# A decoder of twelve blocks on one core: context means taken in the retention stage, and two cross attentions that begin in another order

## The chip, the core and the metric

The kernel runs on one core of a Trainium2 chip. It is one program with one launch. The metric is the device time of that launch in microseconds (us). Timed three times, the kernel before took 3797.38, 3803.58 and 3805.42 us; the median is 3803.58 us.

## The reference

The model is a decoder of four layers with three blocks each (self attention or a relative of it, cross attention, feed-forward). Each block is a residual step on `x`, which has 16 batches of 100 tokens and 256 features, all in f32:

```
x = x + block(layernorm(x), ...)          # twelve times
```

The cross attentions read a context `ctx_1024` of 16 batches, 361 positions and 256 features. Three of the twelve blocks matter here. The first is L0_xattn, whose reference multiplies the token features and the mean of the context over its 361 positions, side by side, with one weight and adds a bias; the mean is the same for all 100 tokens of a batch:

```
L0_xattn: out = concat(x, mean over 361 positions of context, repeated for each token) @ W.T + b
```

The other two are L1_xattn and L3_xattn, attentions with 16 heads of 64 features. L1_xattn has biases on all four projections and a mask over the positions, L3_xattn has neither:

```
q = x @ Wq ; k = context @ Wk ; v = context @ Wv         # 256 -> 1024 = 16 heads x 64
out = softmax(q k^T / 8) v  for each head ; out @ Wo     # 1024 -> 256
```

The block ahead of L0_xattn is L0_attn, a retention (linear attention with decay, a group norm and a gate).

## The kernel before

Each block is a stage. At its end TensorE, ScalarE, VectorE and GpSimd drain and raise a semaphore, and no engine, SyncE's DMA queue included, begins the next stage before all four have. So nothing of a stage, not even its weights' loads, starts ahead of the end of the stage before. Within a stage the order on each engine is written out by hand: each engine has its own function (`tensor`, `scalar`, `vector`, `gpsimd`, `sync`), and semaphores tie them. Two rings of PSUM tiles pass work from TensorE to the others: `one` (four single banks) and `two` (two pairs). TensorE claims the next bank in turn and waits until the engine that reads it has freed it.

The layer norm of the next block runs inside the present stage, batch by batch (`k.nxt`), in groups of four batches (`GB`). For the last group the transposes to feature-major `xnT` run at the beginning of the next stage (`tensor_rest`, `scalar_rest`, `vector_rest`).

In the retention stage a loop over n runs through the batches with a skew: at step n TensorE projects batch n, applies the output weight to batch n-4 (`out`), transposes the gated heads of batch n-3 (`oT`) and multiplies the decayed scores of batch n-1. ScalarE copies the projections out, does its share of the next norm for batch n-4 (`k.nxt.scalar`), then copies half of `oT` for batch n-3; VectorE copies the other half. TensorE's `out` needs both halves.

In the stage of L0_xattn (`context_linear`) SyncE loads the weight, the bias and, through a ring of four tiles, the context of each of the 16 batches; VectorE sums each over its positions, scales the sums, and spreads them over 100 columns. TensorE waits for the whole spread tile before its first product, and then does four products for each batch.

`wide_attention` is the stage of L1_xattn and of L3_xattn. A unit is a pair of heads of one batch, 8 to a batch, 128 in all. Products with the keys' and values' weights are done in a split form: weight and context are each parted into a rounded high part (written by ScalarE) and a low rest (VectorE subtracts), and three products stand for one. The two weights are loaded whole into the tiles `values0` and `values1`, which later hold the values. Ahead of the first scores, the loop's steps n = -8 to -1 do, by `ahead`, the values of batch 0 (six pieces), the queries of units 0 to 3 and the keys of units 0 to 2, and part the context of batch 1. ScalarE writes the high part of queries and keys from PSUM and VectorE the low part, which frees the bank. VectorE also makes the mask's additive row `hide` within `context` (L1_xattn only), for which it waits for the mask's load.

## Time and profile before

| | us |
|---|---|
| median of three timed runs | 3803.58 |
| the profiled execution, its own time | 3802.45 |
| its span, first to last instruction | 3801.1 |
| PE busy | 3043.1 (80%) |
| DVE (VectorE) busy | 2043.5 (54%) |
| ACT (ScalarE) busy | 1342.7 (35%) |
| POOL (GpSimd) busy | 648.6 (17%) |
| mean granted clock of TensorE | 0.892 of 2.4 GHz |

Busy is the time in which an engine had an instruction running; as matmuls are pipelined, a busy PE is not a PE at its peak. PEld is TensorE's weight load, which overlaps PE. The stage of L0_xattn opens at 379.25 us of the span, that of L1_xattn at 853.9 us and that of L3_xattn at 3085.7 us.

### The profile page before, as it was taken

What the parts mean: (1) busy time and instruction counts of PE and PEld (TensorE: products, weight loads), DVE (VectorE), ACT (ScalarE), POOL (GpSimd) and SP (SyncE); (2) the same over time, 40 slices, a digit from 0 to 9 for tenths busy, and PEclk for the clock granted to TensorE, in tenths of its full rate; (3) what the DMA queues carried; (4) which work ended last, traced back from release to release, by engine and by line L of the source; (5) the groups of instructions that cost most, each with busy time, mean ns of one, the idle gap of its engine ahead of it and who ended that gap; (6) DMA issues with size and microseconds to landing.
All of it is one profiled execution on the core that took longest, in us unless ns stands there. A gap on an engine that the chain in (4) does not pass through costs nothing.

```text
span 3801.1 us, 67999 instructions
## 1 busy us (share of the span) xinstructions
PE 3043.1 (80%) x27044; PEld 2408.4 (63%) x27044; DVE 2043.5 (54%) x4881; ACT 1342.7 (35%) x3077; POOL 648.6 (17%) x512
## 2 busy tenths in 40 slices
PE   5998576887999997598688886945864869999996
PEld 3666465556888886355566674635862558788884
DVE  4567503555666666622476774552435655555554
ACT  1111022224444454411344442213531235555552
POOL 1333012001232322000000000032003003222232
PEclk9999688988999998698898887967986989999998
DMA  3000483001000000100100000032311010000000
GB/s 87 1 1 1 144 283 107 6 3 68 14 10 14 10 10 24 37 3 0 30 18 13 17 6 12 2 101 78 116 41 41 2 57 13 9 13 9 9 5 26
DMA packets 94295, 136.95 MB, mean 36 GB/s; under 512 B 15042, under 2 KB 72330, under 8 KB 93856
## 3 DMA queue, kind: packets, MB, share of 16 engines
q1 hardware_dynamic: 87840, 124.65, 10.4%
q0 software_dynamic: 6144, 7.96, 0.7%
q8 instruction: 219, 3.59, 0.4%
q14 instruction: 92, 0.75, 0.1%
HBM read 116.44 MB, written 18.02 MB: 35 GB/s over the span
## 4 chain that ended last, share of the span: by engine, by line
PE 62%; issue 13%; DVE 12%; ACT 5%; POOL 4%; DMA 3%; POOLq 1%; SPq 1%; ACTq 0%; DVEq 0%
PE bank L394 42%; PE bank L1628 4%; PE scores L1602 3%; PE scores L1225 3%; PE bank L1614 2%; PE bank L2023 2%; DVE neg_max L1278 1%; PE scores L1214 1%; PE bank L1254 1%; POOL L_expert_in L914 1%; POOL gathered L933 1%; DVE o L628 1%; PE scores L1991 1%; PE bank L1237 1%; POOL o L663 1%
## 5 line engine op out<-in xcount | busy, mean ns | idle before, releaser
L1876 POOL TENSOR_TENSOR probs<-probs,softmax_small 100x722 f32<-100x722 f32 x256 | 353.0, 1400 | 886.6 <-DVE softmax_small L1812 886.6
L394 PE MATMUL bank<-Wv_hi,context_hi_lo 128*128 128x512 f32 (+3 forms) x960 | 321.7, 383 | 44.5 <-DVE context_hi_lo L1748 35.4
L394 PE MATMUL bank<-context_hi_lo,Wk_hi 128*128 128x362 f32 x1152 | 316.5, 356 | 3.7 <-DVE probsT L2172 3.7
L252 POOL TENSOR_TENSOR rstd<-rstd,minus_half 100x4 f32<-100x4 f32 x56 | 58.1, 1037 | 1328.9 <-DVE rstd L234 1328.5
L394 PEld LDWEIGHTS bank<-context_hi_lo,Wk_hi 128*128 128x128 f32 x1152 | 200.3, 189 | 44.4 <-DVE probsT L2172 4.7
L394 PEld LDWEIGHTS bank<-Wv_hi,context_hi_lo 128*128 128x128 f32 (+1 forms) x960 | 174.3, 186 | 81.9 <-issue 51.1
L1614 PE MATMUL bank<-ident,probs 100*128 100x100 f32 (+1 forms) x1536 | 173.0, 257 | 23.2 <-DVE kT L1771 12.6
L394 PE MATMUL bank<-context_hi_lo,Wk_lo 128*128 128x362 f32 x576 | 188.9, 328 | 0.0
L1614 PEld LDWEIGHTS bank<-ident,probs 100*128 100x128 f32 (+1 forms) x1536 | 158.3, 152 | 47.5 <-DVE kT L1771 16.0
L322 PE MATMUL bank<-ident,xn 100*128 100x100 f32 x384 | 58.1, 312 | 161.5 <-ACT xn L259 95.7
L1717 ACT ACTIVATE probs<-probs,softmax_small 100x361 f32<-100x361 f32 x256 | 150.6, 591 | 101.5 <-DVE softmax_small L1801 101.5
L394 PE MATMUL bank<-Wv_lo,context_hi_lo 128*128 128x512 f32 (+3 forms) x480 | 181.0, 377 | 0.0
L1717 ACT ACTIVATE probs<-scores,softmax_small 100x361 f32<-100x361 f32 x256 | 141.7, 562 | 98.3 <-DVE softmax_small L1806 98.3
L1628 PE MATMUL bank<-probsT,values 128*64 128x100 f32 (+1 forms) x3072 | 161.6, 253 | 14.4 <-DVE probsT L1819 12.5
L1628 PEld LDWEIGHTS bank<-probsT,values 128*64 128x64 f32 (+1 forms) x3072 | 137.2, 137 | 47.4 <-issue 24.4
L1267 ACT ACTIVATE probsT<-scores 100x800 f32<-100x800 f32 (+2 forms) x90 | 79.4, 883 | 246.5 <-PE scores L1225 246.5
L1278 DVE TENSOR_REDUCE neg_max<-scores 100x8 f32<-100x800 f32 (+2 forms) x90 | 94.3, 1048 | 121.7 <-PE scores L1225 121.1
L1602 PE MATMUL scores<-kT,qT 64*100 64x362 f32 x1536 | 158.5, 338 | 0.0
L322 PEld LDWEIGHTS bank<-ident,xn 100*128 100x128 f32 x384 | 47.5, 179 | 174.7 <-ACT xn L259 102.1
L2089 ACT ACTIVATE probs<-scores,neg_max 100x361 f32<-100x361 f32 x256 | 123.8, 565 | 96.8 <-DVE neg_max L2164 96.8
L259 ACT ACTIVATE xn<-x,rstd 100x256 f32<-100x256 f32 x96 | 52.6, 596 | 297.1 <-DVE rstd L241 297.1
L1726 ACT ACTIVATE probsT<-bank 105x200 f32<-105x200 f32 x256 | 84.7, 339 | 205.7 <-PE bank L1614 205.5
(391 smaller groups left out, 7208.7 us busy)
## 6 DMA issues: line engine op xcount, KB each, us to landing
w<-in_L_ffn_W SPq DMA_DIRECT2D x32, 1024.0 KB, 10.1
contextT<-in_ctxT SPq DMA_DIRECT2D x64, 361.0 KB, 3.0
w<-in_L_ffn_moe_w SPq DMA_DIRECT2D x16, 1024.0 KB, 9.8
...
```

What stands on the lines that cost most here:

```text
L322: ins = pe.transpose(bank.t[:, j * T:(j + 1) * T], k.xn[0:T, g * GB + j, c * P:(c + 1) * P], k.ident[0:T, 0:T])
L394: ins = pe.matmul(out, lhsT, rhs, start=(i == 0), stop=(i == len(pairs) - 1))
L1225: last[turned] = pe.matmul(self.scores_of(slot.t, n)[:, j, e * n:(e + 1) * n], fixed, moving, start=self.mask is None, stop=self.mask is N ...
L1267: act.activation(self.pT[step % 3][0:n, :, 0:n].rearrange("p (j e) t -> p j e t", e=2), self.scores_of(self.two.tile(("scoresT", step)), n ...
L1278: dve.tensor_reduce(self.top[step % 2][0:n, self.HD:2 * P - self.HD].rearrange("p (e x) -> p x e", e=2) [:, 0::self.STRIP, :], self.scores ...
L1602: ins = pe.matmul(slot.t[0:T, i, 0:S2 + 1], q[turn % QRING][rows, x, cols], kT[n % KRING][rows, y, :], start=(step == 0), stop=(step == 2))
L1614: ins = pe.transpose(bank.t[0:kn, (2 * j + i) * T:(2 * j + i + 1) * T], probs[n % 4][0:T, i, k0:k0 + kn], k.ident[0:T, 0:T])
L1628: ins = pe.matmul(bank.t[i * HD:(i + 1) * HD, 0:T], v[b % 2][0:kn, kc, (2 * u + i) * HD:(2 * u + i + 1) * HD], pT[n % 2][0:kn, kc, i, :], ...
L1717: ins = act.activation(p[0:T, i, :], source[:, i, :], ACT.Exp, bias=sm[0:T, 1, i:i + 1], scale=-1.0 if masked else 1.0, accum_out=sm[0:T, ...
L1726: act.activation(pT[n % 2][0:kn, KC - 1], one.tile(key)[0:kn, 0:2 * T].rearrange("p (i t) -> p i t", t=T), ACT.Copy).then_inc(one.free(key ...
L1876: pool.tensor_tensor(p, p, inv.unsqueeze(2).broadcast_to([T, 2, S2]), ALU.mult).then_inc(normalised.tick(), 1)
L2089: ins = act.activation(probs[n % 4][0:T, i, :], S[0:T, i, 0:S2], ACT.Exp, bias=top[n % 4][0:T, i:i + 1], scale=1.0)
```

## The change

The change has two parts.

First, the context's means move. The retention stage gets two context tiles; its SyncE function loads the 16 contexts one after another behind the stage's weights, each from the third on once the mean of the batch two before is done. Behind its share of the next norm at each step n >= 4, ScalarE runs two ACTIVATEs (one for each half of the features) that copy 361 columns scaled by 1/361 and accumulate the sum; from the second on, each waits for the one before it. In `context_linear` the loads, the 16 sums and the scaling are gone, the spreading is cut in four, and TensorE waits for the quarter that it needs.

Second, `wide_attention` begins in another order. SyncE issues the keys' weight first, then the context of batch 0, the biases `bk` and `bq`, then the weights of queries and values, and the output weight after them; the first mask's load comes behind all of these. The parting of each weight is done in halves of 512 columns, the first half of the keys' weight ahead of the context. What `ahead` did ahead of the first scores is now done by `first`, in the order: keys of units 0 to 2, queries of units 0 to 3, the six pieces of values, the parting of context 1. TensorE waits with each product for the part of the weight that it reads.

```diff
@@ -103,6 +103,7 @@
+        self.context_mean, self.context_summed = sb("context_mean", [P, DC * B]), self.flag("context_summed")
...
+        ctx, ctx_copy = s.ring("contextT", 2, [P, DC, S2]), s.sb("context_copy", [P, S2])
+        ctx_loaded = [s.flag(f"mean_context_loaded{i}", 16) for i in range(2)]
...
+            for b in range(B):
+                if b >= 2:
+                    nc.sync.wait_ge(*k.context_summed.at(DC * (b - 1)))
+                nc.sync.dma_start(ctx[b % 2][:], k.A["ctxT"][b]).then_inc(ctx_loaded[b % 2].tick(), 16)
...
+            def context_mean(b):
+                act.wait_ge(*ctx_loaded[b % 2].at(b // 2 + 1))
+                for c in range(DC):
+                    if b or c:
+                        act.wait_ge(*k.context_summed.now())
+                    act.activation(ctx_copy[:], ctx[b % 2][:, c, :], ACT.Copy, scale=1.0 / S2,
+                                   accum_out=k.context_mean[:, b * DC + c:b * DC + c + 1]
+                                   ).then_inc(k.context_summed.tick(), 1)
...
                     k.nxt.scalar(n - 4)
+                    context_mean(n - 4)
                 if 3 <= n < B + 3:
...
-        mean = s.sb("context_mean", [P, DC * B])
-        spread = s.sb("context_mean_spread", [P, DC * B, T])
-        ctx = s.ring("contextT", 4, [P, DC, S2])
-        ctx_loaded = [s.loaded() for _ in ctx]
-        summed, spread_done = s.flag("context_summed"), s.flag("mean_spread")
+        spread, spread_done = s.sb("context_mean_spread", [P, DC * B, T]), s.flag("mean_spread")
         one = Turns(k.singles)
-
-        def sync():
-            for b in range(B):
-                if b >= 4:
-                    nc.sync.wait_ge(*summed.at(b - 3))
-                nc.sync.dma_start(ctx[b % 4][:], k.A["ctxT"][b]).then_inc(ctx_loaded[b % 4].tick(), 16)
...
             k.cur.tensor_rest(one)
             pe.wait_ge(*w_loaded.at(1))
-            pe.wait_ge(*spread_done.at(1))
             for b in range(B):
                 bank = one.claim(pe, ("out", b))
+                if b % GB == 0:
+                    pe.wait_ge(*spread_done.at(b // GB + 1))
...
-            for b in range(B):
-                dve.wait_ge(*ctx_loaded[b % 4].at(b // 4 + 1))
-                dve.tensor_reduce(mean[:, b * DC:(b + 1) * DC], ctx[b % 4][:], AX.X, ALU.add).then_inc(summed.tick(), 1)
-            dve.wait_ge(*summed.at(B))
-            dve.tensor_scalar(mean[:], mean[:], 1.0 / S2, None, ALU.mult).then_inc(k.dve_step.tick(), 1)
-            dve.wait_ge(*k.dve_step.now())
-            dve.tensor_copy(spread[:], mean[:].unsqueeze(2).broadcast_to([P, DC * B, T])).then_inc(spread_done.tick(), 1)
+            for g in range(NG):
+                part = slice(g * GB * DC, (g + 1) * GB * DC)
+                dve.tensor_copy(spread[:, part, :], k.context_mean[:, part].unsqueeze(2).broadcast_to([P, GB * DC, T])
+                                ).then_inc(spread_done.tick(), 1)
...
-        wq, wq_loaded = s.weight(tag + "_Wq")
-        wo, wo_loaded = s.weight(tag + "_Wo")
         wk, wv = ([s.sb(f"W{n}_{part}", [P, DC, FEAT], F32R) for part in ("hi", "lo")] for n in "kv")
-        if biased:
-            bq, bq_loaded = s.plain(tag + "_bq")
-            bk, bk_loaded = s.plain(tag + "_bk")
-            bv, bv_loaded = s.row(tag + "_bv", P)
-            bo, bo_loaded = s.row(tag + "_bo")
...
+        sp.dma_start(v[0][:, 0:DC, :], k.A[tag + "_Wk"].rearrange("(c p) n -> p c n", p=P)
+                     ).then_inc(whole_loaded[0].tick(), 16)
+        sp.dma_start(ctx[:], k.A["ctxT"][0]).then_inc(ctx_loaded.tick(), 16)
+        if biased:
+            bk, bk_loaded = s.plain(tag + "_bk")
+            bq, bq_loaded = s.plain(tag + "_bq")
+        wq, wq_loaded = s.weight(tag + "_Wq")
+        sp.dma_start(v[1][:, 0:DC, :], k.A[tag + "_Wv"].rearrange("(c p) n -> p c n", p=P)
+                     ).then_inc(whole_loaded[1].tick(), 16)
+        if biased:
+            bv, bv_loaded = s.row(tag + "_bv", P)
+            bo, bo_loaded = s.row(tag + "_bo")
+        wo, wo_loaded = s.weight(tag + "_Wo")
...
+        def first(queries, keys, values, context):
+
+            for m in range(3):
+                keys(0, m)
+            for m in range(4):
+                queries(0, m)
+            for i, piece in enumerate(PIECES):
+                values(0, *piece, i)
+            context(1)
...
+                if b == 0 and m == 0:
+                    pe.wait_ge(*ctx_lo.at(1))
+                if b == 0 and m % (FC // 2) == 0:
+                    pe.wait_ge(*w_lo.at(m // (FC // 2) + 1))
...
+                if b == 0 and i < 2:
+                    pe.wait_ge(*w_lo.at(3 + i))
...
             k.cur.tensor_rest(one)
-            pe.wait_ge(*wq_loaded.at(1))
-            pe.wait_ge(*w_lo.at(2))
             pe.wait_ge(*pad_set.at(2))
-            for n in range(-UNITS, N + 6, 2):
+            first(queries, keys, values, lambda b: None)
+            for n in range(0, N + 6, 2):
                 for i in range(2):
...
-            for i, (hi, lo) in enumerate((wk, wv)):
+            def weight(i, lo):
                 act.wait_ge(*whole_loaded[i].at(1))
-                act.activation(hi[:], v[i][:, 0:DC, :], ACT.Copy).then_inc(w_hi.tick(), 1)
+                act.activation((wk, wv)[i][0][:, :, lo:lo + BANK], v[i][:, 0:DC, lo:lo + BANK], ACT.Copy
+                               ).then_inc(w_hi.tick(), 1)
+
+            k.cur.scalar_rest()
+            weight(0, 0)
             context(0)
-            k.cur.scalar_rest()
-            for n in range(-UNITS, N + 6, 2):
+            weight(0, BANK)
+            weight(1, 0)
+            weight(1, BANK)
+            first(queries, keys, values, context)
+            for n in range(0, N + 6, 2):
...
-            for i, (hi, lo) in enumerate((wk, wv)):
-                dve.wait_ge(*w_hi.at(i + 1))
-                dve.tensor_tensor(lo[:], v[i][:, 0:DC, :], hi[:].bitcast(F32), ALU.subtract).then_inc(w_lo.tick(), 1)
+            def weight(i, lo):
+                hi, rest = (w[:, :, lo:lo + BANK] for w in (wk, wv)[i])
+                dve.wait_ge(*w_hi.at(2 * i + lo // BANK + 1))
+                dve.tensor_tensor(rest, v[i][:, 0:DC, lo:lo + BANK], hi.bitcast(F32), ALU.subtract
+                                  ).then_inc(w_lo.tick(), 1)
+
             for tile in parts:
                 dve.memset(tile[:, :, :, S2:].bitcast(F32), 0.0).then_inc(pad_set.tick(), 1)
+            k.cur.vector_rest()
+            weight(0, 0)
             context(0)
-            k.cur.vector_rest()
-            for n in range(-UNITS, N + 6, 2):
+            weight(0, BANK)
+            weight(1, 0)
+            weight(1, BANK)
+            first(queries, keys, values, context)
+            for n in range(0, N + 6, 2):
```

The orders below are those on three engines. A row's x2 or x8 counts neighbouring instructions that read alike.

TensorE at the opening of L1_xattn before, from its last rows of the stage ahead (`headsT`, `ident,xn` are transposes; `Wk_hi` products are keys, `Wv_hi` values, `L_xattn_Wq` queries):

```order
L1364 MATMUL bank<-ident,headsT_134 100x128 x2
L322 MATMUL bank<-ident,xn 128x100 x8
L394 MATMUL bank<-Wv_hi,context_hi_lo_146 128x512
L394 MATMUL bank<-Wv_lo,context_hi_lo_146 128x512
L394 MATMUL bank<-Wv_hi,context_hi_lo_146 128x512 x2
...
L394 MATMUL bank<-xnT,L_xattn_Wq 128x400 x2
...
L394 MATMUL bank<-context_hi_lo_146,Wk_hi 128x362 x2
```

and with the change:

```order
L1369 MATMUL bank<-ident,headsT_132 100x128 x2
L323 MATMUL bank<-ident,xn 128x100 x8
L395 MATMUL bank<-context_hi_lo_138,Wk_hi 128x362 x2
L395 MATMUL bank<-context_hi_lo_138,Wk_lo 128x362
...
L395 MATMUL bank<-xnT,L_xattn_Wq 128x400 x8
L395 MATMUL bank<-Wv_hi,context_hi_lo_138 128x512
```

The values, queries and keys that were mixed now stand in blocks, keys first; the number of products is the same.

VectorE at the same place before (`context_hi_lo` is the low part of the context, `hide` the mask's row):

```order
L1842 TENSOR_TENSOR Wk_lo<-values_162,Wk_hi 128x2048
L1842 TENSOR_TENSOR Wv_lo<-values_163,Wv_hi 128x2048
L1844 MEMSET context_hi_lo_146 128x4
L1844 MEMSET context_hi_lo_147 128x4
L1748 TENSOR_TENSOR context_hi_lo_146<-contextT,context_hi_lo_146 128x2x361
L1754 TENSOR_SCALAR hide_179<-mask_177 100x361
L341 COPY xnT<-bank 128x400
L1787 TENSOR_TENSOR values_162<-bank,L_xattn_bv 128x512 x2
L1761 SCALAR_TENSOR_TENSOR qT_148<-bank,L_xattn_bq,qT_148 128x400
```

and with the change:

```order
L342 COPY xnT<-bank 128x400
L1877 TENSOR_TENSOR Wk_lo<-values_154,Wk_hi 128x2x512
L1782 TENSOR_TENSOR context_hi_lo_138<-contextT,context_hi_lo_138 128x2x361
L1788 TENSOR_SCALAR hide_171<-mask_169 100x361
L1877 TENSOR_TENSOR Wk_lo<-values_154,Wk_hi 128x2x512
L1877 TENSOR_TENSOR Wv_lo<-values_155,Wv_hi 128x2x512 x2
L1805 SCALAR_TENSOR_TENSOR kT_150<-bank,L_xattn_bk,kT_150 128x362
L1805 SCALAR_TENSOR_TENSOR kT_151<-bank,L_xattn_bk,kT_151 128x362
L1805 SCALAR_TENSOR_TENSOR kT_152<-bank,L_xattn_bk,kT_152 128x362
L1795 SCALAR_TENSOR_TENSOR qT_140<-bank,L_xattn_bq,qT_140 128x400
```

`hide`, which needs the mask, now stands between the first half of the keys' weight and the rest of the weights, and the copies that free TensorE's banks stand behind all of them.

ScalarE at the end of the retention stage with the change (`xn` is the next norm, `xnT` its transpose, `oT` the heads' transpose; before, the same rows stood there without the four `context_copy` rows):

```order
L260 ACTIVATE xn<-x,rstd 100x256 x2
L528 ACTIVATE context_copy,context_mean<-contextT_35 128x361 x2
L564 ACTIVATE oT_25<-bank 128x400
L333 ACTIVATE xnT<-bank 128x400
L528 ACTIVATE context_copy,context_mean<-contextT_36 128x361 x2
L564 ACTIVATE oT_24<-bank 128x400
L528 ACTIVATE context_copy,context_mean<-contextT_35 128x361 x2
L564 ACTIVATE oT_25<-bank 128x400
L260 ACTIVATE xn<-x,rstd 100x256 x2
L528 ACTIVATE context_copy,context_mean<-contextT_36 128x361 x2
L333 ACTIVATE xnT<-bank 128x400
```

Each pair of means stands behind the norm's row and ahead of the `oT` copy of its step, and the last pair stands behind the stage's last norm.

## Rows read from the trace of the kernel before

**Rows 1.** Windows: busy us and instructions by engine, clock, DMA share, GB/s.
```profile
30.00:379.20 349.20, 307.33 (x1568) 217.80 (x1568) 214.55 (x619) 62.59 (x115) 110.56 (x69) 0.95 0.01 3
379.20:407.20 28.00, 1.58 (x8) 1.29 (x8) 17.02 (x20) 0.51 (x1) 0.00 (x0) 0.50 0.73 234
853.90:874.20 20.30, 1.58 (x8) 1.29 (x8) 5.54 (x6) 4.91 (x4) 0.00 (x0) 0.50 0.73 258
874.20:893.70 19.50, 19.46 (x72) 14.44 (x72) 9.48 (x16) 4.78 (x8) 0.00 (x0) 0.85 0.16 42
3085.60:3103.90 18.30, 1.58 (x8) 1.29 (x8) 5.50 (x6) 4.92 (x5) 0.00 (x0) 0.50 0.69 249
```

**Rows 2.** Chain of waits, 360 to 425 us: start, us, what.
```profile
379.25 3.40 DMA L_xattn_WT<-in_L_xattn_WT
382.65 24.64 issue
407.29 11.31 PE bank L394 x40
```

**Rows 3.** Timeline, 366 to 425 us: start, us, engine, operation [idle before <-releaser].
```profile
378.10 1.10 ACT L259 ACTIVATE xn<-x,rstd 100x256 f32<-100x256 f32 x2 [7.19 <-DVE rstd L241]
...
380.98 0.57 DVE L341 COPY xnT<-bank 128x400 f32<-128x400 f32 x1 [2.27 <-PE bank L322]
...
386.64 3.60 DVE L710 TENSOR_REDUCE context_mean<-contextT 128x2 f32<-128x722 f32 x4 [5.09 <-DMA contextT<-in_ctxT]
...
405.36 1.83 DVE L714 COPY context_mean_spread<-context_mean 128x3200 f32<-128x3200 f32 x1
```

**Rows 4.** Timeline of the retention stage, around ScalarE's copies of `oT`.
```profile
203.32 0.51 ACT L547 ACTIVATE oT<-bank 128x400 f32<-128x400 f32 x1 [2.94 <-PE bank L495]
...
218.89 1.10 ACT L259 ACTIVATE xn<-x,rstd 100x256 f32<-100x256 f32 x2 [6.00 <-DVE rstd L241]
...
219.90 0.48 ACT L547 ACTIVATE oT<-bank 128x400 f32<-128x400 f32 x1
...
355.50 6.41 PE L394 MATMUL bank<-L_Wo,oT 128*100 128x256 f32 x16 [7.33 <-ACT oT L547]
...
364.17 0.41 DVE L599 TENSOR_TENSOR x<-x,bank 100x256 f32<-100x256 f32 x1
```

**Rows 5.** Timeline of L1_xattn: one ACTIVATE that accumulates, and its read-out.
```profile
895.50 0.60 ACT L1717 ACTIVATE probs<-probs,softmax_small 100x361 f32<-100x361 f32 x1 [2.53 <-DVE softmax_small L1801]
...
896.00 0.19 ACT L1717 ACTIVATION_READ_ACCUMULATOR probs<-probs,softmax_small 100x1 f32 x1
```

**Rows 6.** Chain of waits at the openings of L1_xattn and L3_xattn.
```profile
857.50 11.49 DMA values<-in_L_xattn_Wv
...
3087.23 11.50 DMA values<-in_L_xattn_Wv
...
3103.98 19.18 PE bank L394 x70
```

**Rows 7.** Timeline, opening of L1_xattn.
```profile
859.20 0.44 SPq L1563 DMA_DIRECT2D mask<-in_mask  x1
866.51 1.91 ACT L1731 ACTIVATE Wk_hi<-values 128x2048 fp32r<-128x2048 f32 x1 [12.66 <-DMA values<-in_L_xattn_Wk]
868.52 2.29 DVE L1842 TENSOR_TENSOR Wk_lo<-values,Wk_hi 128x2048 fp32r<-128x2048 f32 x1 [15.16 <-ACT Wk_hi L1731]
...
873.18 0.90 DVE L1748 TENSOR_TENSOR context_hi_lo<-contextT,context_hi_lo 128x722 fp32r<-128x722 f32 x1
...
874.00 0.34 DVE L1754 TENSOR_SCALAR hide<-mask 100x361 f32<-100x361 uint8 x1
```

**Rows 8.** Timeline of TensorE in the retention stage: query products behind a pause.
```profile
244.60 2.67 PE L394 MATMUL bank<-xnT,L_Wq 128*128 128x400 f32 x4 [4.44 <-DVE rotary_parts L568]
...
249.08 1.51 PE L394 MATMUL bank<-xnT,L_Wq 128*128 128x400 f32 x4
250.43 1.51 PE L394 MATMUL bank<-xnT,L_Wq_half_swapped 128*128 128x400 f32 x4
```

15 lines of the change are left out of this document (8 added, 7 removed).

## The prediction

> **What bounds the kernel now.** I read the windows of the stretches that the change touches first, then the chain of waits through them, then the timeline for the instruction that each engine waits for.
>
> The windows [rows 1] show two kinds of stretch. In the retention stage TensorE is busy 307 of 349 us and ScalarE only 63, so ScalarE has room in sum; what counts is where it has it. At three stage openings TensorE is busy 1.58 us (eight transposes) of 28.0, 20.3 and 18.3 us, while the DMA engines are at 69 to 73% and 234 to 258 GB/s. Those 66.6 us are what the change works on. From the opening's end to the first scores of L1_xattn TensorE is busy 19.46 of 19.50 us: that part is bound by its own work, at a mean clock of 0.85.
>
> The chain shows why the openings are long. In the stage of L0_xattn the weight lands 3.40 us after its issue, at 382.65, and TensorE's first product starts at 407.29, 24.64 us later, with no releaser named [rows 2]. The timeline names it: VectorE sums contexts as they land, the first at 386.64, and spreads at 405.36 [rows 3]. In L1_xattn and L3_xattn the chain runs over the load of the values' weight, the last of the large loads [rows 6], then ScalarE's parting (1.91 us), VectorE's (2.29) and the context's (0.90) [rows 7].
>
> **L0_xattn.** All loads and sums leave. What is left ahead of the first product is the weight (at 382.65) and the first quarter of the spreading. VectorE ends its copy of `xnT` at 381.55 and a quarter of the 1.83 us spread takes about 0.5 [rows 3], so it is done at 382.1, ahead of the weight. The first product starts at 382.7 in place of 407.3: -24.6 us. The other three quarters (1.5 us) run beside the first batch's products, which are slow there. VectorE also needs the bias, whose landing no row shows; it was issued ahead of the contexts, the first of which had landed by 386.64, so at worst it costs 2 to 3 us. I take nothing, and -22 as the other end.
>
> **Retention.** Added are 32 ACTIVATEs and 16 loads of 361 KB in some 350 us. The loads are nothing beside what the DMA engines can do (share 0.01 there), and the first two stand behind the stage's weights. An accumulating ACTIVATE over 361 columns takes 0.60 us and its read-out another 0.19, starting 0.10 ahead of the end [rows 5]: 0.69, and since the second waits for the first, 1.4 us for a pair. Without the pointer operands of that row it may be 1.2. The sum over 16 batches is 22 us of ScalarE. Three kinds of place:
> - Most steps: ScalarE sat idle 2.94 us before its `oT` copy, waiting for TensorE's transposes [rows 4]. The pair fits in. Cost 0.
> - Steps with a norm group (n = 8, 12, 16): the norm ends at 220.0 and the `oT` copy follows at once at 219.90 [rows 4]. Here the copy comes 1.4 us late. TensorE needs that bank again some 1.4 us after the copy, so I count 0.2 us for each of two. At n = 16 TensorE did wait for this copy (7.33 us, then it starts at 355.50), but its 16 products end at 361.9 and VectorE comes to add them only at 364.17 [rows 4], 2.3 us later. Cost 0. Together +0.4, at worst +3.
> - The last step: the pair for batch 15 stands behind the stage's last norm, which ends at 379.2 and opens the next stage [rows 3]. Nothing covers it: +1.4 us, though ScalarE had been idle 7.19 us just before.
>
> The page "ScalarE: Activation LUTs" of the Trainium skill (section "What ACT_TABLE_LOAD costs") gives an ACTIVATE with immediate scale and bias 186 ns + 0.833 ns for each column, an estimate of 0.49 us for 361; by it a pair would take 1.2 us and the last step cost 0.2 us less.
>
> **Opening of L3_xattn.** The keys' weight is now the first load. 512 KB took 3.40 us [rows 2]. A further MB takes 2.5 us: the keys' weight let ScalarE begin at 866.51, the next MB was there at 857.50 + 11.49 = 868.99 [rows 6, 7]. So 1 MB lands 4.65 us after the opening, at 3090.3 (opening 3085.7). Then half a weight on ScalarE (1.05), half on VectorE (1.2), the context's low part (0.90), and 0.2 of hand-over: TensorE starts at 3093.6 in place of 3103.98 [rows 6]. The 0.36 MB of context lands 0.9 us behind the weight, while ScalarE is at the first half. The values' weight has 3.36 MB up to its own end: 3.40 + 2.86 x 2.5 = 10.55, so 3096.2; VectorE has its last half parted at about 3099.7 and frees the first keys' bank at 3100.3. TensorE has by then three keys and one query to do: the stretch of 19.5 us at 0.85 is 16.6 us of work at full clock; queries step at 1.35 us [rows 8], four are 5.4; the other 11.2 I part by columns (18 products of 362, 36 of 512) into 2.9 for the keys and 8.3 for the values. Keys and one query are 4.25 at full clock, 8.5 at half, which lasts to 3102. So no stall, and all of the shift stays: -10.4. The parting of context 1 now stands right ahead of the first maxima and delays the first softmax by some 1.6 us; TensorE has other products to do in the meantime, I take 0.3. Sum -10.1 (ends -8 and -11).
>
> **Opening of L1_xattn.** The same up to TensorE's start: 853.9 + 4.65 + 1.05 + 1.2 + 0.9 + 0.2 = 861.9 in place of 874.2. But VectorE now waits for the mask within `context`, ahead of three halves of weights and of every copy that frees a bank. The mask's load stands behind the same 5 MB as before. In the trace it was issued at 859.20, and `hide` ran at 874.00 without a wait [rows 7]; between these any landing is possible. The nearest row is the load ahead of it, at 868.99; with the context's 0.36 MB that makes 870.0, which I take. Then `hide` 0.34, three halves at 1.2, one keys' copy at 0.6: the first bank is free at 874.6. TensorE has four banks and has filled them (keys 0 to 2, query 0) by about 870.4, so it stands for 4 us. A pause of 4.44 us left it at the lower clock level: the first product after it took 2.67 us, later ones 1.51 [rows 8]. What is left is 16.6 - 4.25 = 12.35, with as much slow clock as the old stretch had (0.15 of 19.5 = 2.9): 874.6 + 15.2 = 889.8 against 893.7. Gain 3.9, less 0.2 for the first softmax: -3.7. With the mask at 874.0 the gain is 0; with the mask in time it is 12.3.
>
> The page "DMA: Bandwidth & Descriptors" (section "Queues, rings and completion order") says that descriptors are taken in ring order on each DMA engine but that "completion is **not FIFO per issuing engine**". By ring order the mask is as late as I take it, by the second half it may be earlier. No row here settles it; that is the first rival.
>
> **The sum.** Against the profiled execution (3802.45; span 3801.1): -24.6 + 0.4 + 1.4 - 10.1 - 3.7 = -36.6, so 3765.8. The median of the timed runs is 1.1 above the profiled one, so I predict 3766.
>
> **Rivals.**
> - *The mask is there early.* VectorE never waits, and L1_xattn gains 12.1 in place of 3.7: 3766 - 8.4 = 3758. For it: the load is small, and nothing in the rows says that it came after the context. Against: all its 5 MB of predecessors are in the same queue. Chance 0.13.
> - *The openings' gain is given back.* The late first softmax and the late mask row push VectorE's work into the loop, and both openings together bring nothing: 3766 + 13.8 = 3780. Against: TensorE is what sets the pace of that stretch [rows 1]. Chance 0.07.
> - *The means stand on the path in every step.* If VectorE's and TensorE's slack ahead of `oT` is not there, 1.4 us comes on top in 14 more steps: 3766 + 19.6 = 3785. Against: the 2.94 us. Chance 0.05.
> - *Slower: the means also cost TensorE its clock.* If ScalarE's pair makes TensorE pause in each step so that it drops to the lower level, each drop costs what [rows 8] show: two products took 4.48 us (244.60 to 249.08) where 2.7 would do, 1.8 us. 16 x (1.4 + 1.8) = 51 us of cost against 38.4 of gain: about 3815. It decides from 2.4 us a step. Chance 0.02; the 4.44 us pause that brought such a drop is far longer than 1.4 us.
>
> **How the numbers follow.** The forecast has 0.73, with its own range from the bounds: 3760 to 3773. The mask rival reaches down to 3756; 3777 at the top takes in part of the second. What is left outside is 3780 and above, and some of the timing scatter (3797 to 3805 for the same kernel): range 3756 to 3777. A difference under 0.2% (7.6 us) could not be told from no change. All cases but the last are faster by more; leaving 0.02 for what I have not seen: faster 0.96, same 0.02, slower 0.02.
>
> **What would show it.** In the stage of L0_xattn the first product should start about 3.4 us after the opening, and ScalarE should run two ACTIVATEs after its last norm in the retention stage with the next stage opening behind them. ScalarE's `oT` copies should come after an idle of 1.5 us in most steps. In L3_xattn TensorE should start some 8 us after the opening and have its scores 19.5 us later. In L1_xattn it should start at the same distance, stop after one query for about 4 us, and go on when VectorE has copied the first key; VectorE should show a wait for the mask's load before `hide`. The prediction is wrong if that wait is absent or much longer, if the weight of keys takes over 6 us as a lone load, or if TensorE's idle time in the retention stage grows by more than some us.

## The result, and the profile after

The changed kernel takes 3765.51 us, the median of four runs from 3763.74 to 3768.56. The kernel before, run beside it, took 3800.48 (3796.51 to 3805.42, four runs). The ratio is 0.9908, interval 0.9894 to 0.9921: 35 us less. The forecast was 3766, with 36.6 us less than the profiled execution before. The profiled execution after took 3768.56 us with a span of 3767.2.

First the busy times of after, from its page.

```profile
PE 3038.3 (81%) x27044; PEld 2403.4 (64%) x27044; DVE 2029.3 (54%) x4871; ACT 1355.0 (36%) x3145; POOL 656.8 (17%) x512
```

TensorE is busy 5 us less of 3767, ScalarE 12 us more, VectorE 14 us less. That says that some work changed hands, and nothing of the 35 us. Those show in the windows, cut as in [rows 1]: length, then busy us (instructions) of PE, PEld, DVE, ACT and POOL, then TensorE's granted clock, DMA share and GB/s.

```profile
30.00:380.10 350.10, 306.80 (x1568) 217.29 (x1568) 214.66 (x619) 79.04 (x179) 110.50 (x68) 0.95 0.06 20
380.20:383.80 3.60, 1.55 (x8) 1.25 (x8) 1.94 (x4) 0.50 (x1) 0.00 (x0) 0.50 0.52 174
825.40:833.50 8.10, 1.58 (x8) 1.29 (x9) 2.70 (x5) 3.28 (x4) 0.00 (x0) 0.50 0.85 324
833.50:861.80 28.30, 22.48 (x70) 16.08 (x70) 11.16 (x16) 6.49 (x10) 0.00 (x0) 0.79 0.31 107
3062.60:3070.60 8.00, 1.58 (x8) 1.29 (x8) 2.72 (x6) 3.21 (x4) 0.00 (x0) 0.50 0.88 325
```

The three openings in which TensorE does nothing but eight transposes are 3.6, 8.1 and 8.0 us long; they were 28.0, 20.3 and 18.3. The fourth row is the stretch from the first key product to the first scores of L1_xattn: 28.3 us with TensorE busy 22.5. In [rows 1] it was busy for the whole of its 19.5. The 12.2 us that the opening lost are mostly back in there.

**The opening of L0_xattn.** The timeline of after around the end of the retention stage (start, us, engine, line, operation, and in brackets the idle time before it and its releaser).

```profile
377.87 1.09 ACT L260 ACTIVATE xn<-x,rstd 100x256 f32<-100x256 f32 x2 [7.20 <-DVE rstd L242]
378.86 0.49 ACT L528 ACTIVATE context_copy<-contextT 128x361 f32<-128x361 f32 x1
379.25 0.19 ACT L528 ACTIVATION_READ_ACCUMULATOR context_copy<-contextT 128x1 f32 x1
379.47 0.51 ACT L528 ACTIVATE context_copy<-contextT 128x361 f32<-128x361 f32 x1
379.88 0.19 ACT L528 ACTIVATION_READ_ACCUMULATOR context_copy<-contextT 128x1 f32 x1
380.13 0.38 SPq L177 DMA_DIRECT2D L_xattn_WT<-in_L_xattn_WT  x1
...
382.35 2.02 DVE L718 COPY context_mean_spread<-context_mean 128x800 f32<-128x800 f32 x4
383.83 2.03 PE L395 MATMUL bank<-L_xattn_WT,xnT 128*100 128x256 f32 x4 [2.08 <-DMA L_xattn_WT<-in_L_xattn_WT]
```

Two things are to be seen. TensorE's first product now waits for the weight and for nothing else, 3.70 us after the opening at 380.13; before it was 28.04 (379.25 to 407.29, [rows 2]). And the last pair of means stands bare between the last norm and the opening: from the norm's start to the opening it is 2.26 us, before 1.15 [rows 2, 3].

**The opening of L1_xattn**, which begins at 825.37.

```profile
830.13 1.06 ACT L1758 ACTIVATE Wk_hi<-values 128x1024 fp32r<-128x1024 f32 x1 [3.21 <-DMA values<-in_L_xattn_Wk]
...
833.52 0.94 PE L395 MATMUL bank<-context_hi_lo,Wk_hi 128*128 128x362 f32 x2 [6.54 <-DVE context_hi_lo L1782]
...
836.25 2.01 ACT L1758 ACTIVATE Wv_hi<-values 128x1024 fp32r<-128x1024 f32 x2 [3.34 <-DMA values<-in_L_xattn_Wv]
...
838.91 1.50 PE L395 MATMUL bank<-xnT,L_xattn_Wq 128*128 128x400 f32 x4
...
841.90 0.35 DVE L1788 TENSOR_SCALAR hide<-mask 100x361 f32<-100x361 uint8 x1 [8.63 <-DMA mask<-in_mask]
...
845.57 1.59 DVE L1805 SCALAR_TENSOR_TENSOR kT<-bank,L_xattn_bk,kT 128x362 fp32r<-128x362 f32 x3
846.21 0.50 PEld L395 LDWEIGHTS bank<-xnT,L_xattn_Wq 128*128 128x128 f32 x2 [6.44 <-DVE kT L1805]
846.21 7.32 PE L395 MATMUL bank<-xnT,L_xattn_Wq 128*128 128x400 f32 x12 [5.80 <-DVE kT L1805]
...
861.82 1.24 PE L1630 MATMUL scores<-kT,qT 64*100 64x362 f32 x12
```

TensorE starts 8.15 us after the opening, does three keys and one query, and stands 5.80 us. What it waits for is VectorE's first copy of a key, and the row that holds VectorE back stands three rows higher: `hide`, 8.63 us idle, released by the mask's load at +16.5. The twelve query products behind the pause take 7.32 us. In L3_xattn, which has no mask, the same rows read:

```profile
3070.82 0.94 PE L395 MATMUL bank<-context_hi_lo,Wk_hi 128*128 128x362 f32 x2 [6.62 <-DVE context_hi_lo L1782]
...
3077.37 4.30 PE L395 MATMUL bank<-xnT,L_xattn_Wq 128*128 128x400 f32 x12 [0.38 <-DVE kT L1808]
```

The pause is 0.38 us and the twelve products take 4.30. L3_xattn opened at 3062.58 and has its first scores at 3089.96.

**Where the 35 us are.** The lengths of all stages, measured from SyncE's first issue in each, for this and the later kernels (us; one profiled execution each; the last one, mix, only up to the first issue of the output's store, so that some 9.5 us behind it are missing in every row). The change touches four stages: retention, L0_xattn and the two named wide.

```
               reten- L0_   ffn0   latent wide1  qffn   conv   narrow MoE    relat. wide3  mix
               tion   xattn               L1                                        L3
before         379.25 67.07 214.89 192.70 649.66 101.52 248.52 437.97 604.83 189.26 646.20 59.65
before again   378.36 66.74 215.29 187.89 647.16 101.53 248.78 441.11 604.96 186.22 646.16 59.56
after          380.13 42.40 215.23 187.61 644.67 100.44 248.75 441.16 611.33 190.86 636.09 59.12
after again    376.86 42.42 214.98 192.52 644.24 100.80 251.03 441.29 604.93 187.09 636.27 59.10
means only     377.49 42.43 214.87 187.94 647.32 101.49 248.66 438.04 604.59 190.79 645.45 59.43
openings only  380.85 67.21 215.21 187.82 644.62 101.86 247.52 437.69 612.65 188.49 636.48 59.31
mask early     376.56 42.93 214.69 186.39 639.66 101.47 248.14 437.98 615.55 188.89 636.14 59.63
hide late      378.05 43.07 215.22 192.76 635.94 101.45 248.67 441.14 604.58 191.78 638.18 59.34
PE filled      376.81 43.03 214.97 186.27 643.29 101.86 247.43 441.26 612.04 193.91 636.12 59.06
mean ahead     375.82 43.02 215.14 192.87 647.16 100.41 248.64 441.13 604.66 191.87 638.04 59.29
best           378.43 42.80 214.71 186.49 636.10 101.54 248.08 441.36 612.03 190.88 638.34 59.30
halved         381.87 42.96 214.80 186.55 636.38 101.85 247.73 441.05 604.50 191.48 634.65 59.45
mask early 128 376.27 42.91 214.91 186.37 639.96 101.87 247.59 441.11 604.70 190.61 636.32 59.09
means thrice   388.01 41.84 214.12 187.83 644.80 101.85 247.68 440.94 604.54 191.80 638.29 59.24
```

From before to after the touched stages change by +0.9, -24.7, -5.0 and -10.1: -38.9 in all. The other eight give back 5.2 of them, though not a line of these stages differs. The table speaks against an effect of the change: latent is 186.3 to 187.9 or 192.5 to 192.9 in any kernel, narrow about 438 or 441, the mixture of experts (MoE) 604.5 to 605.0 or 611 to 616, and latent is short and long in two executions of before as in two of after. These stages come in lengths of their own from one execution to the next. Two pairs of windows, over latent and over the mixture of experts, of before:

```profile
661.20:853.90 192.70, 155.19 (x2540) 110.51 (x2540) 108.61 (x228) 52.36 (x86) 4.03 (x4) 0.90 0.03 8
2291.60:2896.40 604.80, 388.10 (x3496) 322.64 (x3496) 273.69 (x547) 178.19 (x257) 94.30 (x92) 0.79 0.19 59
```

and of after:

```profile
637.80:825.40 187.60, 148.58 (x2540) 105.47 (x2541) 108.64 (x228) 52.30 (x86) 4.04 (x4) 0.95 0.03 8
2260.40:2871.70 611.30, 387.12 (x3496) 321.89 (x3496) 273.79 (x547) 177.84 (x257) 102.17 (x92) 0.78 0.19 58
```

The 5.1 us of latent go with TensorE's granted clock (0.90 against 0.95, 6.6 us of PE busy time); the 6.5 of the mixture of experts go with 7.9 us more on GpSimd. Which is cause and which effect is not shown. So single runs of one kernel differ by 5 to 10 us for reasons outside the change, and in what follows a step is read from the distance between two rows of its own stage, the whole kernel's time only beside it.

The touched stages scatter too. Behind their first scores the wide stages last either 608.2 to 608.8 us or 609.7 to 610.3 in all executions but one (611.2), with the old opening and with the new one. That is why L1_xattn's stage is 5.0 us shorter from before to after while its first scores come only 3.3 us sooner. From the opening to these scores L1_xattn has 39.8, 38.8 and 38.7 us in the three executions with the old opening, and 34.7 to 36.5 in the five with the new one and the mask's wait; L3_xattn has 36.7 to 37.4 and, `halved` aside, 27.4 to 28.1. The retention stage, with one and the same code, is 375.8, 378.4 and 381.9 in the three kernels below that take the means ahead of the norm.

### The profile page after: what moved, and what is told of

Its sections match the earlier page's. It is cut to its first block, busy times and chain, and to the rows that moved or that the text cites. A ratio compares the mean times of both kernels' runs of the same rounds, so it can differ in the third digit from the quotient of the medians.

```text
span 3767.2 us, 68081 instructions
## 1 busy us (share of the span) xinstructions
PE 3038.3 (81%) x27044; PEld 2403.4 (64%) x27044; DVE 2029.3 (54%) x4871; ACT 1355.0 (36%) x3145; POOL 656.8 (17%) x512
## 4 chain that ended last, share of the span: by engine, by line
PE 60%; issue 13%; DVE 13%; ACT 5%; POOL 4%; DMA 3%; POOLq 1%; SPq 1%; ACTq 0%; DVEq 0%
PE bank L395 40%; PE bank L1656 4%; PE scores L1630 3%; PE scores L1230 3%; PE bank L1642 2%; PE bank L2065 2%; DVE neg_max L1283 1%; PE scores L1219 1%; PE bank L1259 1%; DVE o L645 1%; POOL L_expert_in L919 1%; POOL o L680 1%; PE scores L2033 1%; POOL gathered L938 1%; POOL gn_small L676 1%
## 5 line engine op out<-in xcount | busy, mean ns | idle before, releaser
L1642 PEld LDWEIGHTS bank<-ident,probs 100*128 100x128 f32 (+1 forms) x1536 | 157.2, 151 | 47.1 <-DVE kT L1805 16.1
```

What stands on the lines that cost most here:

```text
L1642: ins = pe.transpose(bank.t[0:kn, (2 * j + i) * T:(2 * j + i + 1) * T], probs[n % 4][0:T, i, k0:k0 + kn], k.ident[0:T, 0:T])
```

## The experiments

### The two kernels again, and each half alone

`before_again` and `after_again` are the two kernels unchanged. `means_only` has the change but for `wide_attention`; `openings_only` has the new `wide_attention` alone.

```diff
 # means_only: wide_attention as before, all else as after
 # openings_only: wide_attention as after, all else as before
```

Expected of `means_only`: 

> The changed retention and L0_xattn stages with the wide attentions as before. Theory: 24.6 us less in L0_xattn, 1.1 more at the end of the retention stage, nothing in the openings: 3800.5 - 23.5 = about 3777. Rival (the openings give more than the profile of after shows, 3 us each from the loop behind them): 3781 or more here, since the means would then account for less.

Expected of `openings_only`: 

> The changed beginning of the wide attentions with the means as before. Theory: 3.3 us less in L1_xattn's opening and 10.1 in L3_xattn's: 3800.5 - 13.4 = about 3787, and VectorE again waits some 8 us for the mask in L1_xattn. Rival (the gain of the openings is given back in the loops): 3795 or more.

Expected of the repeats: 

> The kernel before, profiled once more, so that each stage's length can be compared with itself. Theory (sum of the stages that the change touches, the rest scatters): stages that the change does not touch differ between two profiles of one kernel by as much as they did between before and after, the latent attention (before 192.7 us, after 187.6) and the MoE stage (604.8 and 611.3) by 3 to 7 us; the stages of retention (379.3), L0_xattn (67.1) and the openings of L1_xattn (39.8 to the first scores) and L3_xattn (37.4) repeat within 1 us. Rival (the change itself shifts the untouched stages): all twelve stages repeat within 1 us of the first profile of before.

 

> The changed kernel, profiled once more. Theory: L0_xattn 42.4, opening of L1_xattn 36.4 to its first scores, L3_xattn 636.1 repeat within 1 us, while latent attention, narrow attention and MoE stage move by some us against the first profile of after (187.6, 441.2, 611.3). Rival: these three repeat too, and the change costs about 5 us outside the places it touches.

Measured: `means_only` 3775.94 (3769.43 to 3790.99, seven runs), ratio 0.994 (0.9923 to 0.9958), or -16 to -29 us with -23 in the middle. `openings_only` 3788.78 (3780.82 to 3799.10, ten runs), ratio 0.9965 (0.9952 to 0.9978), or -8 to -18 with -13 in the middle. The repeats, single runs, took 3794.65 and 3762.31; in `after_again` the distance from L1_xattn's opening to its scores is 35.97 us (36.45 in after), in L3_xattn 27.49 (27.38). Two things came otherwise than expected of the repeats: the mixture of experts repeated in before (604.8 and 605.0), where latent moved by 4.8 us and narrow by 3.1, and the retention stage, which was expected to repeat within 1 us, moved by 0.9 in before but by 3.3 in after.

The halves add up within their intervals: 23 + 13 = 36 against 35 for both. The stages say it more sharply. In `means_only` L0_xattn's stage is 42.43 us as in after, and both wide stages have their old lengths; in `openings_only` it is the other way round. The mask's wait is in the second half as well:

```profile
867.38 0.35 DVE L1783 TENSOR_SCALAR hide<-mask 100x361 f32<-100x361 uint8 x1 [7.91 <-DMA mask<-in_mask]
```

### Is it the mask that costs L1_xattn its gain?

Two ways of taking the wait away. `mask_early` issues the first mask's load right behind the first context. `hide_late` keeps the order of the loads and makes the row `hide` behind the first products' copies.

```diff
 # mask_early
         sp.dma_start(ctx[:], k.A["ctxT"][0]).then_inc(ctx_loaded.tick(), 16)
+        if masked:
+            sp.dma_start(mask[0][0:T, :], k.A["mask"][0:1, 0:S2].broadcast_to([T, S2])
+                         ).then_inc(mask_loaded[0].tick(), 16)
...
-                if masked:
+                if masked and b >= 1:
 # hide_late
...
+                if masked and b >= 1:
+                    hide_row(b)
+
+            def hide_row(b):
                 if masked:
                     dve.wait_ge(*mask_loaded[b % 2].at(b // 2 + 1))
...
-            first(queries, keys, values, context)
+            first(queries, keys, values, lambda b: None)
+            hide_row(0)
+            context(1)
```

Expected of `mask_early`: 

> The changed kernel with the first mask's load issued right behind the first context in L1_xattn, in place of behind all weights. Theory (VectorE's wait for the mask's load is what stops TensorE after its first four products): no wait ahead of hide, TensorE does not pause, first scores 28 us after the opening in place of 36.4, the stage 636 us in place of 644.5: 3765.5 - 8.4 = about 3757. Rival (TensorE would stop anyway, for the values' weight or for banks): 3763 or more, with the first scores at 34 us or later.

Expected of `hide_late`: 

> The changed kernel with the loads in its own order, but VectorE makes the first hide row behind the first keys, queries and values instead of within the parting of the first context. Theory (it is where VectorE waits, not how the loads queue): the same gain as from the early load, first scores about 28 us after the opening, about 3757. Rival (the queue's order delays something else that TensorE needs, and the early load mends that): no gain here, 3765.

Measured: `mask_early` 3759.08 (3757.84 to 3763.80, four runs), ratio 0.9893 (0.9876 to 0.9910). `hide_late` 3756.69 (3749.32 to 3762.14, four runs), ratio 0.9878 (0.9857 to 0.9900). First `hide_late`, whose stage opens at 829.10:

```profile
837.41 0.94 PE L395 MATMUL bank<-context_hi_lo,Wk_hi 128*128 128x362 f32 x2 [6.69 <-DVE context_hi_lo L1782]
...
840.14 2.01 ACT L1758 ACTIVATE Wv_hi<-values 128x1024 fp32r<-128x1024 f32 x2 [3.34 <-DMA values<-in_L_xattn_Wv]
...
844.15 4.30 PE L395 MATMUL bank<-xnT,L_xattn_Wq 128*128 128x400 f32 x12 [0.36 <-DVE kT L1809]
...
856.74 1.24 PE L1630 MATMUL scores<-kT,qT 64*100 64x362 f32 x12
...
857.45 0.34 DVE L1792 TENSOR_SCALAR hide<-mask 100x361 f32<-100x361 uint8 x1
```

The pause is 0.36 us, the twelve products take 4.30 as in L3_xattn, and the scores come 27.64 us after the opening, 8.8 us sooner than in after (36.45) and 12.2 sooner than before (39.8). The row `hide` waits for nothing. The stage is 635.9 us against 644.7. Nothing but the place of the row changed in this kernel (context 1 is parted behind it as before), so the mask's wait is what took 8 to 9 us of the gain.

`mask_early`, whose stage opens at 820.57:

```profile
828.72 0.34 DVE L1791 TENSOR_SCALAR hide<-mask 100x361 f32<-100x361 uint8 x1
...
833.96 2.00 ACT L1761 ACTIVATE Wv_hi<-values 128x1024 fp32r<-128x1024 f32 x2 [5.58 <-DMA values<-in_L_xattn_Wv]
835.05 2.36 DVE L1880 TENSOR_TENSOR Wv_lo<-values,Wv_hi 128x1024 fp32r<-128x1024 f32 x2 [4.86 <-ACT Wv_hi L1761]
...
837.97 4.30 PE L395 MATMUL bank<-xnT,L_xattn_Wq 128*128 128x400 f32 x12 [2.55 <-DVE kT L1808]
```

The mask's wait is gone, yet TensorE pauses 2.55 us and the scores stand at +30.0 where 28 was forecast. What VectorE comes to last is now the values' weight: ScalarE gets it at +13.4, in `hide_late` at +11.0. A load of 35 KB has put back a load of 1 MB behind it by 2.4 us (the other executions with the mask's load last have +10.9 to +11.4, `halved` aside).

### What does the small load do to the large ones?

`mask_early_128` writes the early mask to all 128 partitions of the tile in place of 100.

```diff
-            sp.dma_start(mask[0][0:T, :], k.A["mask"][0:1, 0:S2].broadcast_to([T, S2])
+            sp.dma_start(mask[0][:], k.A["mask"][0:1, 0:S2].broadcast_to([P, S2])
```

Expected: 

> The kernel with the mask's load behind the first context, this load made 128 rows high in place of 100. With 100 rows the values' weight was ready for VectorE 14.4 us after the opening, with the mask's load at the end of the queue 12.1. Theory (100 rows go to fewer DMA engines, which then hold up their share of the large loads behind): with 128 rows it is there at 12.5 or earlier. Rival (361-byte rows are slow as such): still 14 us or more.

Measured: one run of 3753.12 us; the values' weight at ScalarE at 833.97, +13.5, the pause 2.83 us, the scores at +30.1. Nothing moved: 128 rows are as bad as 100. If the number of rows decides over how many DMA engines a load is spread, as the expectation supposed, that is not the cause; how these rows were spread no row here shows. The windows show a part of it. Of `mask_early_128` (opening 820.46), from 3.5 us behind the opening on:

```profile
824.00:825.00 1.00, 0.00 (x0) 0.00 (x0) 0.00 (x0) 0.00 (x0) 0.00 (x0) 0.50 0.98 396
825.00:827.20 2.20, 0.00 (x0) 0.00 (x0) 0.65 (x1) 1.74 (x3) 0.00 (x0) 0.50 0.53 158
827.20:829.00 1.80, 0.15 (x1) 0.19 (x2) 1.80 (x4) 0.96 (x2) 0.00 (x0) 0.50 0.91 334
829.00:834.00 5.00, 5.00 (x20) 4.85 (x21) 0.98 (x1) 0.03 (x1) 0.00 (x0) 0.63 1.02 417
```

and of `hide_late` (opening 829.10), where the mask comes last:

```profile
832.60:834.00 1.40, 0.00 (x0) 0.00 (x0) 0.00 (x0) 0.00 (x0) 0.00 (x0) 0.50 1.02 407
834.00:836.00 2.00, 0.00 (x0) 0.00 (x0) 0.89 (x1) 1.98 (x3) 0.00 (x0) 0.50 1.07 406
```

With the mask in third place and 128 rows the DMA engines are only half busy (0.53, 158 GB/s) for 2.2 us, just behind the keys' weight and the context, though SyncE had issued the queries' weight at 823.10, 2 us earlier. At 0.53 and 0.91 of full share that is 2.2 x 0.47 + 1.8 x 0.09 = 1.2 us lost. (In `mask_early`, with 100 rows, the share is 0.73 at 232 GB/s over 1.6 us and 0.88 over the next 2.0, 0.7 us lost; up to the values' weight the engines moved 13.4 us x 319 GB/s = 4.3 MB.) A further part shows in the bytes: up to the values' weight the engines moved 13.5 us x 305 GB/s = 4.1 MB here and 11.0 us x 347 = 3.8 MB in `hide_late`, 0.3 MB or 0.7 us at 417 GB/s that can only belong to loads behind it in the queue. The two parts make 1.9 of the 2.4 to 2.5 us. Why the engines stand half idle near a load with rows of 361 bytes, no run here settles: no run has a load of the same size with longer rows in this place. That 28 rows more change nothing rests on one run.

### What does the pause itself cost?

`pe_filled` gives TensorE 26 transposes that nobody reads, between the first query and the pause's end.

```diff
             def queries(g, m):
+                if masked and g == 0 and m == 1:
+                    for i in range(26):
+                        pe.transpose(k.pairs[1].t[:, 0, 0:P], k.ident[:], k.ident[:])
```

Expected: 

> The changed kernel with 26 transposes of the identity into an unused score bank between query 0 and query 1 of L1_xattn, so that TensorE is busy while it waits for VectorE; the wait itself stays. Theory (half of what the pause costs is the lower clock level after it): queries 1 to 3 take about 4.1 us in place of 6.85, first scores at 33.6 us in place of 36.4, about 3763. Rival (the three queries are slow for the wait on banks and not for the clock): still 6.8 us, first scores at 36.4 or later.

Measured: 3768.27 (3757.80 to 3771.23, four runs), ratio 0.9909 (0.9886 to 0.9931). The stage opens at 821.08.

```profile
835.47 3.00 PE L1593 MATMUL scores<-ident 128*128 128x128 f32 x26
...
837.56 0.35 DVE L1791 TENSOR_SCALAR hide<-mask 100x361 f32<-100x361 uint8 x1 [8.53 <-DMA mask<-in_mask]
841.87 4.30 PE L395 MATMUL bank<-xnT,L_xattn_Wq 128*128 128x400 f32 x12 [3.40 <-DVE kT L1808]
...
854.46 1.24 PE L1633 MATMUL scores<-kT,qT 64*100 64x362 f32 x12
```

VectorE waits for the mask as before and TensorE resumes at +20.79 (+20.84 in after), but its idle stretch is 3.40 us instead of 5.80, and behind it the twelve query products take 4.30 us instead of 7.32. The granted clock over the products up to the first values is 1.00 (841.87 to 845.69), in after 0.55 (846.21 to 853.06): of the two levels, 2.4 GHz here and for the most part 1.2 GHz there. The scores come at +33.4, 3.1 us sooner. So of the 8.8 us that the mask's wait costs, some 3 are the lower clock level behind the pause and 5.7 the standing. The 3 us are those of this execution of after: in the four other executions with the wait and without the filling, the twelve products took 6.78, 5.79, 6.82 and 5.76 us, 1.5 to 2.5 us more than 4.30. The stage is 643.3 us, 1.0 to 1.4 shorter, since behind the scores it was of the longer kind (609.9 us against 608.2). The whole kernel's time, 3768.27 where about 3763 was expected, does not show the gain.

### What do the means cost ScalarE and the steps?

`mean_ahead` takes the pair of means ahead of ScalarE's share of the norm in each step. `means_thrice` takes each mean three times.

```diff
 # mean_ahead
-                    k.nxt.scalar(n - 4)
-                    context_mean(n - 4)
+                    context_mean(n - 4)
+                    k.nxt.scalar(n - 4)
 # means_thrice
                 for c in range(DC):
                     if b or c:
                         act.wait_ge(*k.context_summed.now())
+                    for _ in range(2):
+                        act.activation(ctx_copy[:], ctx[b % 2][:, c, :], ACT.Copy, scale=1.0 / S2,
+                                       accum_out=k.context_mean[:, b * DC + c:b * DC + c + 1]
+                                       ).then_inc(k.act_step.tick(), 1)
+                        act.wait_ge(*k.act_step.now())
```

Expected of `mean_ahead`: 

> The changed kernel with ScalarE's two means ahead of its share of the next norm in each step, in place of behind it. Theory: in the last step the pair falls into the 7 us in which ScalarE waits for that norm, so the stage of L0_xattn opens right behind the norm's two rows (0.05 us) and not 1.1 us later; nothing else moves. Rival (the pair delays the norm in other steps): the retention stage is no shorter, or longer by 1 us and more for each group of four batches.

Expected of `means_thrice`: 

> The changed kernel with each mean taken three times (its value is the same), so that ScalarE spends about 3.5 us for a pair in place of 1.2. Theory (the pairs lie in ScalarE's idle time of 2.9 us in most steps; only the last step is bare): 2.3 us more at the stage's end and under 1 us in each of the other steps, retention stage 380 to 389 us. Rival (ScalarE's time stands on the path in each step): 16 x 2.3 = 37 us more, 414 us or longer.

Measured, one run each: `mean_ahead` 3768.93 us, `means_thrice` 3771.74. Both are above after's median; `mean_ahead` has the long kind of latent and a wide stage of 647.2 us, places that its edit does not touch. In `mean_ahead` nothing stands between the last norm and the opening of the next stage:

```profile
374.67 1.09 ACT L260 ACTIVATE xn<-x,rstd 100x256 f32<-100x256 f32 x2 [6.08 <-DVE rstd L242]
375.82 0.38 SPq L177 DMA_DIRECT2D L_xattn_WT<-in_L_xattn_WT  x1
```

From the norm's start to the opening it is 1.15 us, as before the change; in after 2.26. So the bare pair costs 1.11 us, and can be had back. The retention stage as a whole is 375.8 us here, but it is 376.9 and 380.1 in two executions of after and 378.4 and 379.3 in two of before: the whole stage does not resolve 1 us.

In `means_thrice` the same distance is 383.23 to 388.01, 4.78 us: 3.63 for three pairs, 1.26 for each of the two that were added. Within the steps:

```profile
200.55 0.19 ACT L533 ACTIVATION_READ_ACCUMULATOR context_copy<-contextT 128x1 f32 x1
200.64 0.48 ACT L569 ACTIVATE oT<-bank 128x400 f32<-128x400 f32 x1
204.60 0.60 ACT L552 ACTIVATE v<-bank 100x512 f32<-100x512 f32 x1 [3.47 <-PE bank L395]
```

and in after, the same step:

```profile
203.06 0.51 ACT L564 ACTIVATE oT<-bank 128x400 f32<-128x400 f32 x1 [1.83 <-PE bank L502]
```

Three pairs use up the idle time ahead of `oT`, but ScalarE then waits 3.47 us for TensorE's next projection (4.04 in after): it has caught up. The stage is 388.0 us, 8 to 11 more than in the two executions of after and 6 to 12 more than in all with single pairs (375.8 to 381.9), of which 2.5 are the bare end. If the pairs had stood on the path in each step, two more pairs in 14 steps would have cost 14 x 2.5 = 35 us. The slack that the prediction counted on is there, and larger than the one idle stretch showed; with two more pairs a step costs some tenths of a us.

### A version that beats both

`best` joins `hide_late` and `mean_ahead`. `halved` adds to it that the keys' weight is loaded in two halves with the context between them, and that the values' weight is parted behind the copies of the first keys (`weights`).

```diff
-        sp.dma_start(v[0][:, 0:DC, :], k.A[tag + "_Wk"].rearrange("(c p) n -> p c n", p=P)
-                     ).then_inc(whole_loaded[0].tick(), 16)
+        second_loaded, Wk = s.loaded(), k.A[tag + "_Wk"].rearrange("(c p) n -> p c n", p=P)
+        sp.dma_start(v[0][:, 0:DC, 0:BANK], Wk[:, :, 0:BANK]).then_inc(whole_loaded[0].tick(), 16)
         sp.dma_start(ctx[:], k.A["ctxT"][0]).then_inc(ctx_loaded.tick(), 16)
+        sp.dma_start(v[0][:, 0:DC, BANK:], Wk[:, :, BANK:]).then_inc(second_loaded.tick(), 16)
...
             for m in range(3):
                 keys(0, m)
+            weights()
```

The fence shows `halved` in part; its other lines carry the second half's semaphore and move VectorE's and ScalarE's parting of the values' weight into `weights`.

Expected of `best`: 

> The changed kernel with both repairs: VectorE's first hide row behind the first keys, queries and values, and ScalarE's means ahead of the norm. Theory: 8.8 us less in L1_xattn's opening and 1.1 at the end of the retention stage against the changed kernel, 3765.5 - 9.9 = about 3756. Rival (the 1.1 us comes back, as the means delay the norm groups elsewhere): 3757 or more, with a retention stage of 378 us or more in place of about 376.

Expected of `halved`: 

> The kernel called best, with the keys' weight loaded in two halves around the first context, and the values' weight parted behind the first keys. Theory (the opening is the first load's landing plus the partings): TensorE starts 6.7 us after the opening in place of 8.2 in both wide attentions and does not pause in L1_xattn, first scores at 26 us in place of 27.6 (L1_xattn) and 27.4 (L3_xattn): 3 us less than best, about 3753. Rival (an extra load costs as much as it saves): start at 8 us and no gain.

Measured over five rounds: `best` 3759.31 (3752.05 to 3761.01, four runs), ratio 0.9876 (0.9858 to 0.9894); `halved` 3752.93 (3751.18 to 3757.24, four runs), ratio 0.9867 (0.9850 to 0.9884). `best` came out above the 3756 that was expected, and by both signs that its expectation names (3757 or more, a retention stage of 378 us or more) on the side of the rival. But its trace has the opening 1.15 us behind the last norm's start, as in `mean_ahead`, and the same retention code took 375.8, 378.4 and 381.9 us; whether the means ahead of the norm cost something in other steps is not shown either way. In `halved` L1_xattn opens at 826.18 and L3_xattn at 3049.17:

```profile
830.12 1.06 ACT L1760 ACTIVATE Wk_hi<-values 128x1024 fp32r<-128x1024 f32 x1 [2.38 <-DMA values<-in_L_xattn_Wk]
...
833.50 0.94 PE L395 MATMUL bank<-context_hi_lo,Wk_hi 128*128 128x362 f32 x2 [5.71 <-DVE context_hi_lo L1782]
...
852.53 1.24 PE L1632 MATMUL scores<-kT,qT 64*100 64x362 f32 x12
...
3056.45 0.94 PE L395 MATMUL bank<-context_hi_lo,Wk_hi 128*128 128x362 f32 x2 [5.65 <-DVE context_hi_lo L1782]
```

ScalarE begins 3.94 us after the opening (4.76 in after, 4.92 in `hide_late`, 5.25 in `best`), TensorE at +7.32 and +7.28 (8.15 and 8.24 in after; 6.7 was expected), and the scores stand at +26.35 in L1_xattn (27.64 in `hide_late`, 27.95 in `best`) and at +25.95 in L3_xattn (28.10 in `best`). TensorE has no pause behind the first query any more. So the two edits of `halved` give 0.8 to 1.3 us at the start and 1.3 to 2.2 by the scores; half a megabyte less ahead of ScalarE would be worth 1.25 us at 2.5 us a MB. The stages' lengths blur this: behind the scores L1_xattn was of the longer kind in `halved` and L3_xattn in `best`, so that L1_xattn's stage is 636.4 us against 636.1 in `best`, and L3_xattn's 634.7 against 638.3. `halved` lies below both given kernels: its interval against before is clear of after's 0.9894 to 0.9921, though the two were timed in different rounds. Against `best` the intervals overlap, and of the 6.4 us between the two medians the two openings explain under 4.

## Why the prediction was right, point by point

- **L0_xattn, -24.6 us.** The first product starts 24.34 us sooner after the opening, the stage is 24.67 shorter. The weight took 3.66 us where [rows 2] had 3.40, hence the small difference. The bias cost nothing. The other three quarters of the spreading delayed nothing either; two of them still fell into the wait for the weight.
- **The norm steps, +0.4.** Below what the stage resolves, but the steps' rows bear the account out. TensorE's weight loads now wait twice for ScalarE's `oT` copy, 0.7 us in all, where 0.4 was counted. At n = 16 TensorE waited 8.45 us in place of 7.33, and VectorE's addition came 10.28 us behind the norm's start against 10.26 before: cost 0, as said.
- **The idle time ahead of `oT`, 1.5 us forecast.** It is 1.83: the 2.94 of [rows 4] less a pair of 1.2 would be 1.7.
- **The last pair, +1.4.** Mis-sized by 0.3: it measured 1.11. The ACTIVATE was taken at 0.60 from [rows 5], whose operands differ; the row of after has 0.49 to 0.51, and the read-out overlaps the end. The second starts 0.61 behind the first, where 0.69 was taken. The Trainium skill's page "ScalarE: Activation LUTs" (section "What ACT_TABLE_LOAD costs") has figures by which I estimate 0.49 us for 361 columns, and the trace agrees with it (median 0.501 over 32).
- **L3_xattn, -10.1.** Opening to scores is 27.38 us against 37.42 before: -10.0, the stage -10.1. TensorE started at +8.24 where +7.9 was said: 1 MB alone landed 0.1 to 0.2 later than 4.65, and the context's parting came behind. There was a pause of 0.38 us where none was forecast, and the clock rose soon enough to make up for it. The 0.3 us that were taken for the late first softmax do not show: behind the scores the stage has 608.8 us before and 608.7 after.
- **L1_xattn, -3.7.** Opening to scores is 36.45 us against 39.8: -3.3. The steps come in the order that was named. The mask landed at +16.5 (said: +16.1), TensorE resumed at +20.84 (+20.7). The pause is 5.8 us, not 4, since TensorE came to its end sooner: the keys and one query were done at +15.0, not at +16.5, because its clock rose in the middle of them (granted 0.50 up to 838.0, 0.86 over the next 2.4 us). That did not move the end. Behind the pause the twelve query products took 3.0 us more than at full clock (7.32 against 4.30); 2.9 was counted.
- **The rival of an early mask.** The mask was late. The prediction gave 12.1 us for L1_xattn with the mask in time; `hide_late`, which takes the wait away by another way, shows 12.2 to the scores (11.1 against the shortest old opening). The page "DMA: Bandwidth & Descriptors" (section "Queues, rings and completion order") of the Trainium skill has descriptors taken in ring order on each DMA engine. The trace agrees: the output weight, ahead of the mask in the queue, landed 12.2 us after its issue at 829.36, and `hide` followed on the mask at 841.90, 0.3 us later. The same load moved early wasn't free, which none of the rivals had.
- **Openings' gain given back, means on the path in every step, clock loss in every step.** All three fall: the stages keep the 10.0 and 3.3 us; two more pairs in each step cost 6 to 12 us in a stage, not 35; the clock of the retention stage is 0.95 before and after.
- **The sum.** -24.6, +1.1, -10.0 and -3.3 make -36.8 by the distances between rows; the timed medians differ by 35.0, with an interval of -30 to -40. The agreement to 0.5 us with the forecast median is luck in good part: stages that nobody touched move by 5 to 10 us between executions, L1_xattn's gain is 2.3 to 5.1 us depending on which two executions are compared, and the last step of the sum has a slip, as 3765.8 and 1.1 make 3766.9 and not 3766.
